# Attention and ternary feed-forward block on one core: token scales, weight steps, the transition and the last tile in another order, and the down projection three tiles behind

## The chip, the cores and the metric

The kernel runs on one core of a Trainium2 chip. The metric is the device time of one execution in microseconds (us). Engines are named as in the profile: PE (matrix products), PEld (its weight loads), DVE (vector), ACT (activations), POOL (general), SP (a queue that only issues transfers here). Each engine runs its own instructions in the order in which they are written; a semaphore holds an instruction until another engine or a transfer has done its part.

## The reference

The input x has 8 batches of 256 tokens with 256 features; a context has 64 keys per batch. Of the helpers only the quantisers are written out here.

```python
def _act_quant(x):
    scale = 127.0 / jnp.clip(jnp.max(jnp.abs(x), axis=-1, keepdims=True), 0.0001, None)
    y = jnp.clip(jnp.round(x * scale), -128, 127) / scale
def _ternary_quant(w):
    s = jnp.mean(jnp.abs(w))
    wq = jnp.round(jnp.tanh(w / (s + EPS))) * jnp.arctanh(s)
def _linear_bit(x, w, g):
    return jnp.einsum('bsd,od->bso', _act_quant(_rmsnorm(x, g)), _ternary_quant(w))

x = x + xattn(layernorm(x), ctx_512, Wq, Wkv_expand, Wout)   # 16 heads, causal mask, softmax
z = layernorm(x)
h = silu(_linear_bit(z, w1, g1)) * _linear_bit(z, w2, g2)    # 1024 hidden features
out = x + _linear_bit(h, w3, g3)
```

## The kernel before

The order of every engine is written out by hand; there is no scheduler. A batch b is 256 tokens, that is two tiles of 128 tokens (t = 0, 1); a tile of the second part is T = 2b + t, 0 to 15.

**First part.** After the loads, iteration j (0 to 6) overlaps batches j - 1, j and j + 1. For batch j + 1 PE makes the scores in the PSUM tile `wide`, DVE takes their maxima (`maximum`, tile `max_part`) and splits them (`split_maxima`), PE transposes them, DVE copies them (`maxT`), PE subtracts them, ACT takes the exponentials (`exponentials`, tile `probs`, two instructions, one for each t), POOL adds the halves of each row (`half_sums`, two instructions), and DVE ends the row sums (`sums`). For batch j PE transposes and weighs (`weigh`), DVE divides (`divide`, tile `attnT`) and PE projects (`project`). For batch j - 1 DVE adds the residual (`residual`), measures it (`measure_sum`, `aggregate_sum`), applies gains (`centre_gain`, tile `u`) and takes the maximum per token (`token_max`). `measure` and `aggregate` do the first layer norm's statistics of later batches inside iterations 0, 1 and 3.

**Token scales.** From the statistics POOL makes a factor per token (`factor`, tile `fb_a`, and `fb_127a` = 127 times it), and from it and the maximum the tile `m_x` (`token_scales`). DVE takes a reciprocal (`token_recip`), POOL multiplies (`token_quant_scales`, tile `qs_x`), ACT quantises the batch (`quantise`, tile `q_x`), and SP transposes it by DMA (`tokens_T`, tile `xqT`). In iterations 2 to 6 ACT quantises batch j - 2.

**Weight steps.** The three weights are made ternary in iterations 2 to 5: ACT takes the tanh, POOL issues a casting DMA (`ternary`), and POOL works out arctanh of the means in many instructions on three columns (`series_start`, `series_end`, `series_range`, `log_branch`).

**Second part.** For each tile PE makes two products (`up(T, 0)` into `wide[:, 0:1024]`, `up(T, 1)` into the other half), ACT applies silu (`silu`), DVE multiplies (`gated`, tile `hh`), POOL multiplies by the gain (`gained`, line 522, tile `c_h` in `w_in`), ACT sums the squares (`square`), POOL works out a bound (`scales`), DVE takes the maximum (`hidden_max`) and the scales (`hidden_scale`), ACT quantises (`quantise_hidden`, tile `q_h`), SP transposes it by DMA (`hidden_T`, tile `hT`, two buffers), PE makes the output product (`down`), and DVE adds the residual (`finish`), which SP stores. PE runs `down(T - 2)` behind `up(T + 1, 1)` and `up(T + 2, 0)`; in T = 1 to 7 three idle products on ones stand ahead of them (`fill(3)`). Batch 7's attention is ended between these tiles, and batches 6 and 7 are quantised there. The last two tiles are transposed on PE. The last tile's gain product is done by DVE (line 1160).

## Time and profile before

| what | value |
|---|---|
| median of 2 runs | 174.3 us (172.17 and 176.42) |
| profiled execution, its own time | 173.52 us |
| its span, first to last instruction | 171.5 us |
| mean granted TensorE clock, as a share of full speed | 0.99 |
| busy share of the span: PE, DVE, ACT, POOL | 84%, 81%, 77%, 71% |

The span and the execution's own time differ by 2.0 us that lie outside the instructions. Busy shares are means over a first part in which one batch passes through all engines in a chain, and a second part in which tiles follow one another in a pipeline, so they name no bound; each part has to be read by itself.

### The profile page before, as it was taken

The page shows a single profiled execution, that of the slowest core. Times are in us where ns is not written, and L with a number is a line of the kernel's source. Part 1 is how long each engine was busy: PE and PEld are TensorE (multiplying, and loading weights), DVE is VectorE, ACT ScalarE, POOL GpSimd, SP SyncE. Part 2 cuts the span into 40 slices and gives each one's busy share as a digit, 9 for nine tenths or more (in the row PEclk, how much of TensorE's full clock was granted, in tenths as well). Part 3 has the DMA queues.
Part 4 walks back from the last instruction along what each step waited for, and adds up shares of the span by engine and source line. Part 5 has one row for each costly group of instructions (what it writes and reads, how often), then busy time and mean ns, then how long its engine had stood idle before and what let it go on. Part 6 is the DMA issues. An engine that isn't in the chain of part 4 may idle for free.

```text
span 171.5 us, 3053 instructions
## 1 busy us (share of the span) xinstructions
PE 143.5 (84%) x966; PEld 97.4 (57%) x972; DVE 139.8 (81%) x276; ACT 132.4 (77%) x195; POOL 121.2 (71%) x214
## 2 busy tenths in 40 slices
PE   7898989979899898995995979867799639889472
PEld 7775866747577475673673747445465325454351
DVE  0446787999979979769797779999988977899982
ACT  2023998585696996967999997989979984999770
POOL 8440935819266695887738879999999997899720
PEclk9999999999999999999999999999999996999999
DMA  5999994000003320330230021262744564445612
GB/s 155 283 393 384 376 362 160 0 6 2 0 2 61 126 52 9 126 61 22 100 63 4 14 47 28 42 119 48 152 109 121 111 137 92 90 96 121 153 43 85
DMA packets 31983, 18.67 MB, mean 109 GB/s; under 512 B 23840, under 2 KB 30304, under 8 KB 31968
## 3 DMA queue, kind: packets, MB, share of 16 engines
q1 hardware_dynamic: 30992, 16.39, 35.8%
q0 software_dynamic: 432, 1.57, 2.5%
q10 hardware_dynamic: 544, 0.52, 1.1%
q8 instruction: 8, 0.13, 0.3%
q14 instruction: 7, 0.06, 0.1%
HBM read 9.04 MB, written 2.10 MB: 65 GB/s over the span
## 4 chain that ended last, share of the span: by engine, by line
DVE 28%; PE 24%; POOL 23%; issue 10%; ACT 7%; DMA 6%; SPq 1%; POOLq 0%; DVEq 0%; ACTq 0%
POOL w_in L522 7%; DVE max_part L1002 7%; PE bank L585 7%; POOL half_sum L379 6%; DVE c_max L1167 5%; DVE hh L1155 4%; PE bank L661 3%; PE wide L604 3%; DMA ctxT<-in_ctxT 3%; DMA hT<-q_h 3%; DVE row_sum L1021 3%; PE bank L652 2%; PE wide L747 2%; POOL r_h L529 2%; DVE fb_bn L1040 2%
## 5 line engine op out<-in xcount | busy, mean ns | idle before, releaser
L522 POOL TENSOR_TENSOR w_in<-hh,g3b 128x1024 f32<-128x1024 f32 x15 | 35.4, 2363 | 0.9 <-DVE hh L1155 0.9
L747 PE MATMUL wide<-wT,xqT 128*128 128x512 bf16 x122 | 31.4, 392 | 3.1 <-DVE hh L1155 2.7
L379 POOL TENSOR_TENSOR half_sum<-probs 128x512 f32<-128x512 f32 x16 | 20.0, 1272 | 17.7 <-ACT probs L845 17.4
L825 ACT COPY probsT<-bank 128x512 f32<-128x512 f32 x32 | 17.3, 597 | 8.3 <-PE bank L561 8.2
L780 PE MATMUL bank<-wT,hT 128*128 128x256 bf16 x112 | 15.0, 278 | 8.5 <-DMA hT<-q_h 8.4
L747 PEld LDWEIGHTS wide<-wT,xqT 128*128 128x128 f16 x128 | 12.2, 100 | 16.1 <-issue 3.2
L923 ACT ACTIVATE w_in<-wide,dq_x 128x1024 f32<-128x1024 f32 x16 | 17.6, 1102 | 4.1 <-PE wide L747 4.1
L1155 DVE TENSOR_TENSOR hh<-w_in,wide 128x1024 f32<-128x1024 f32 x16 | 19.4, 1211 | 1.4 <-PE wide L747 1.4
L1167 DVE TENSOR_REDUCE c_max<-w_in 128x1 f32<-128x1024 f32 x16 | 19.4, 1214 | 1.0 <-POOL w_in L522 0.9
L1002 DVE TENSOR_REDUCE max_part<-wide 128x16 f32<-128x1024 f32 x16 | 18.7, 1213 | 0.9 <-PE wide L604 0.8
L929 ACT ACTIVATE sq_junk<-hh,root_x 128x1024 bf16<-128x1024 f32 x16 | 18.3, 1141 | 1.4 <-DVE hh L1155 1.4
L780 PEld LDWEIGHTS bank<-wT,hT 128*128 128x128 f16 x112 | 10.5, 100 | 15.3 <-DMA hT<-q_h 12.9
L845 ACT ACTIVATE probs<-wide,ln_rstd 128x1024 f32<-128x1024 f32 x16 | 17.0, 1115 | 1.2 <-PE wide L620 1.2
L585 PE MATMUL bank<-xT,wqT 128*128 128x256 f32 x64 | 17.6, 402 | 0.0
L941 ACT ACTIVATE q_h<-w_in,qs_h 128x1024 f16<-128x1024 f32 x14 | 16.0, 1143 | 1.2 <-DVE qs_h L1176 1.1
L661 PE MATMUL bank<-woutT,attnT 128*128 128x256 f32 x64 | 15.6, 386 | 0.8 <-DVE attnT L1029 0.8
L561 PE MATMUL bank<-ident,probs 128*128 128x128 f32 x128 | 15.8, 277 | 0.0
L604 PE MATMUL wide<-k_diag,qT 64*128 64x256 f32 x128 | 15.8, 378 | 0.0
L561 PEld LDWEIGHTS bank<-ident,probs 128*128 128x128 f32 x128 | 13.8, 141 | 2.8 <-issue 2.3
L1021 DVE TENSOR_REDUCE row_sum<-half_sum 128x32 f32<-128x1024 f32 x8 | 9.7, 1216 | 5.8 <-POOL half_sum L379 5.7
L585 PEld LDWEIGHTS bank<-xT,wqT 128*128 128x128 f32 x64 | 11.0, 189 | 5.4 <-issue 4.5
L661 PEld LDWEIGHTS bank<-woutT,attnT 128*128 128x128 f32 x64 | 11.5, 190 | 3.7 <-DVE attnT L1029 2.2
(142 smaller groups left out, 294.4 us busy)
## 6 DMA issues: line engine op xcount, KB each, us to landing
out<-y SPq DMA_DIRECT2D x16, 128.0 KB, 2.0
wT<-w_int POOLq DMA_DIRECT2D x3, 512.0 KB, 3.0
w_in<-in_w1T SPq DMA_DIRECT2D x1, 1024.0 KB, 7.7
xT<-in_xT SPq DMA_DIRECT2D x1, 1024.0 KB, 11.5
x_sb<-in_x SPq DMA_DIRECT2D x1, 1024.0 KB, 12.9
w_in<-in_w2T SPq DMA_DIRECT2D x1, 1024.0 KB, 15.9
w_in<-in_w3T SPq DMA_DIRECT2D x1, 1024.0 KB, 15.2
x_sb<-in_x SPq DMA_DIRECT2D x2, 256.0 KB, 5.4
```

What stands on the lines that cost most here:

```text
L379: last = g.tensor_tensor(out=half_sum[:, t, :, :], in0=e[:, :, 0, :], in1=e[:, :, 1, :], op=ALU.add)
L522: g.tensor_tensor(out=c_h[:, t, :], in0=hh[:, t, :], in1=g3b[:], op=ALU.mult).then_inc(c_ready, 1)
L561: return nc.tensor.matmul(out, in_, ident[0:n, 0:n], is_transpose=True, start=True, stop=True)
L585: last = nc.tensor.matmul(bank5[:, oc * S:(oc + 1) * S], wqT[:, kc, oc * P:(oc + 1) * P], xT[:, kc, b * S:(b + 1) * S], start=(kc == 0), s ...
L604: last = nc.tensor.matmul(wide[:, n:n + PR * SK], qT[rows, c, t * P:(t + 1) * P], k_diag[rows, b % 2, c, :, :], start=(t == 1 and c == 0), ...
L661: last = nc.tensor.matmul(bank4[:, t * D:(t + 1) * D], attnT[:, c, t * P:(t + 1) * P], woutT[:, c, :], start=(c == 0), stop=(c == DC - 1))
L747: last = nc.tensor.matmul(wide[:, (w * 2 + n) * 512:(w * 2 + n + 1) * 512], xqT[:, T, w * DC + c, :], wT[:, cols:cols + 512], start=(c == ...
L780: last = nc.tensor.matmul(down_bank(T), h, w_cols[:, n, :], start=(n == 0), stop=(n == HC - 1))
L929: a.activation(sq_junk[:, t, :], hh[:, t, :], ACT.Square, scale=root_x[:, b, t, 1:2], accum_out=sum_sq[:, t:t + 1]).then_inc(sq_ready, 1)
L1002: v.tensor_reduce(out=max_part[:, 2 * t:2 * t + 2, 0, :], in_=by_head(wide, t).rearrange("p (g n) k -> p g n k", g=2), op=ALU.max, axis=AX ...
L1155: v.tensor_tensor(hh[:, t, :], gate[:, t, :], wide[:, H:2 * H], ALU.mult).then_inc(hh_ready, 1)
L1167: v.tensor_reduce(out=c_max[:, t:t + 1], in_=c_h[:, t, :], op=ALU.max, axis=AX.X, apply_absolute_value=True).then_inc(cm_ready, 1)
```

## The change

Token scales: `fb_127a` is gone. The multiplication that makes `qs_x` moves from POOL to DVE (one `scalar_tensor_tensor` behind the reciprocal, in `token_quant_scales`), and stands in iteration j for batch j - 1, ahead of `sums(j + 1)` and of the `measure` of iterations 1 and 3. On POOL `factor(j - 1)` goes ahead of the two `half_sums` and `token_scales(j - 1)` between them. ACT quantises batch j - 1 at the end of iteration j (1 to 5) in place of batch j - 2 behind the exponentials.

On DVE, iteration 1, from the gains of batch 0 to the residual (`BN_STATS` and `BN_AGGR` on `ln_bn` and `ln_mv` are `measure` and `aggregate`). Before:

```order
L1053 SCALAR_TENSOR_TENSOR u<-x_sb,fb_mv,g 128x512 x2
L1060 TENSOR_REDUCE u_max<-u 128x4
L1029 TENSOR_TENSOR attnT<-bank,recipT 128x512
L984 BN_STATS ln_bn<-x_sb 128x6 x2
L989 BN_AGGR ln_mv<-ln_bn 128x2 x2
L1021 TENSOR_REDUCE row_sum<-half_sum 128x32
```

On DVE at the same place, after:

```order
L1068 TENSOR_REDUCE u_max<-u 128x4
L1037 TENSOR_TENSOR attnT<-bank,recipT 128x512
L1073 RECIPROCAL rm_x<-m_x 128x4
L1076 SCALAR_TENSOR_TENSOR qs_x<-rm_x,fb_a 128x4
L992 BN_STATS ln_bn<-x_sb 128x6 x2
L997 BN_AGGR ln_mv<-ln_bn 128x2 x2
L1029 TENSOR_REDUCE row_sum<-half_sum 128x32
```

Two small instructions, the first of which waits for POOL's `m_x`, now stand between the division and the statistics, with the row sums behind them.

On POOL, iteration 4, from the cast of the second weight to the half sums (`w_tmp` is the weight series, `ln_ve` and `ln_rstd` the layer norm of batches 6 and 7, `um_x` and `m_x` the token scales). Before:

```order
L403 TENSOR_TENSOR qs_x<-rm_x,fb_127a 128x4
L470 DMA wT<-w_int 128x2048
L437 TENSOR_TENSOR w_tmp<-w_tmp 128x3
L438 TENSOR_SCALAR w_tmp<-w_tmp 128x3
L437 TENSOR_TENSOR w_tmp<-w_tmp 128x3
L438 TENSOR_SCALAR w_tmp<-w_tmp 128x3
L437 TENSOR_TENSOR w_tmp<-w_tmp 128x3
L438 TENSOR_SCALAR w_tmp<-w_tmp 128x3
L448 TENSOR_TENSOR w_tmp<-w_tmp,w_s 128x3
L379 TENSOR_TENSOR half_sum<-probs 128x512 x2
```

On POOL at the same place, after:

```order
L470 DMA wT<-w_int 128x2048
L379 TENSOR_SCALAR ln_ve<-ln_mv 128x4
L381 TENSOR_TENSOR ln_rstd<-ln_ve,neg_half 128x4
L439 TENSOR_TENSOR w_tmp<-w_tmp 128x3
L440 TENSOR_SCALAR w_tmp<-w_tmp 128x3
L395 TENSOR_SCALAR fb_ve<-fb_mv 128x2
L398 TENSOR_TENSOR fb_a<-fb_ve,neg_half 128x2
L390 TENSOR_TENSOR half_sum<-probs 128x512
L403 TENSOR_TENSOR um_x<-u_max,fb_a 128x4
L407 TENSOR_SCALAR m_x<-um_x 128x4
L390 TENSOR_TENSOR half_sum<-probs 128x512
```

The wait for DVE's reciprocal (`qs_x`) and five of the seven series steps have left the front of the half sums; the token scales stand between the two halves.

Transition and second part: `up(0, 0)` goes ahead of `project(6)`; DVE does `gated(0)` behind the statistics and gains of batch 6; attention of batch 7 is spread over T = 1 to 3; the idle products become one each in T = 2 to 4; `down` follows three tiles behind up to tile 10 and two behind from there, with three `hT` buffers. On PE, from the first tiles of the second part to the first `down` (`wT,hT`), before:

```order
L652 MATMUL bank<-probsT,v_pair 32x256 x8
L747 MATMUL wide<-wT,xqT 128x512 x4
L661 MATMUL bank<-woutT,attnT 128x256 x4
L747 MATMUL wide<-wT,xqT 128x512 x4
L570 MATMUL bank<-ones 128x128 x3
L747 MATMUL wide<-wT,xqT 128x512 x8
L570 MATMUL bank<-ones 128x128 x3
L747 MATMUL wide<-wT,xqT 128x512 x8
L780 MATMUL bank<-wT,hT 128x256 x8
```

On PE at the same place, after:

```order
L719 MATMUL wide<-wT,xqT 128x512 x12
L652 MATMUL bank<-probsT,v_pair 32x256 x8
L719 MATMUL wide<-wT,xqT 128x512 x4
L567 MATMUL bank<-ones 128x128
L719 MATMUL wide<-wT,xqT 128x512 x8
L661 MATMUL bank<-woutT,attnT 128x256 x4
L567 MATMUL bank<-ones 128x128
L719 MATMUL wide<-wT,xqT 128x512 x8
L787 MATMUL bank<-wT,hT 128x256 x8
```

The first `down` has one more tile of `up` products ahead of it, the attention of batch 7 comes later, and the idle products are fewer. The core of the diff (the POOL and DVE orders shown above are left out where they say the same):

```diff
-        hT = sb("hT", [P, 2, HC, P], fp16)
+        hT = sb("hT", [P, 3, HC, P], fp16)
+        SPLIT = 5 * H // 8
                 def hidden_T(T, t):
                     sp.wait_ge(qh_ready, T + 1)
-                    need(sp, down_done, T - 1)
-                    sp.dma_start_transpose(hT[:, t, :, :], q_h[:, t, :]).then_inc(hT_landed[t], 16)
+                    need(sp, down_done, T - 2)
+                    sp.dma_start_transpose(hT[:, T % 3, :, :], q_h[:, t, :]).then_inc(hT_landed[t], 16)
...
-                for T in range(NT + 2):
-                    if T == 2:
+                for T in range(NT + 3):
+                    if T == 3:
                         tokens_T(6)
-                    if T == 6:
+                    if T == 9:
                         tokens_T(7)
...
-                keep_warm(2)
-                value_of(0)
-                value_of(1)
                 pe.wait_ge(wqT_set, 1)
...
                 subtract_maxima(0)
+                value_of(0)
+                value_of(1)
...
-                    if live_tile(T - 2):
+                    if live_tile(T - 3) and T <= NT - 3:
+                        down(T - 3, 1 - t)
+                    if live_tile(T - 2) and T >= NT - 3:
                         down(T - 2, t)
...
+                def token_quant_scales(b):
                     need(dve, mx_ready, b + 1)
                     v.reciprocal(rm_x[:, b, :, :], m_x[:, b, :, :]).then_inc(rmx_ready, 1)
+                    need(dve, b_a, b + 1)
+                    need(dve, rmx_ready, b + 1)
+                    v.scalar_tensor_tensor(out=qs_x[:, b, :, :], in0=rm_x[:, b, :, :], scalar=127 * HALF_STEP,
+                                           in1=fb_a[:, b, :].unsqueeze(2).to_broadcast([P, TB, 2]), op0=ALU.mult,
+                                           op1=ALU.mult).then_inc(qsx_ready, 1)
...
                 def gained(T, t):
                     need(dve, hh_ready, T + 1)
-                    v.tensor_tensor(c_h[:, t, :], hh[:, t, :], g3b[:], ALU.mult).then_inc(last_c_ready, 1)
+                    v.tensor_tensor(c_h[:, t, SPLIT:H], hh[:, t, SPLIT:H], g3b[:, SPLIT:H],
+                                    ALU.mult).then_inc(last_c_ready, 1)
```

The last tile's gain product is thus shared: POOL takes 640 of its 1024 columns and DVE 384.

## Rows read from the trace of the kernel before

**Rows 1.** Windows: length, busy us of PE, PEld, DVE, ACT, POOL; clock, DMA, GB/s.

```profile
31.78:87.08 55.30, 49.92 (x375) 35.28 (x373) 48.33 (x97) 44.41 (x70) 37.49 (x70) 1.00 0.18 48
95.92:102.70 6.78, 5.80 (x48) 3.59 (x47) 5.73 (x11) 6.38 (x13) 5.08 (x15) 1.00 0.20 39
102.70:142.80 40.10, 31.67 (x184) 18.99 (x185) 35.45 (x65) 35.18 (x51) 37.35 (x56) 0.98 0.46 95
```

**Rows 2.** Timeline of DVE, iterations 4 and 5: start, length, instruction, idle before.

```profile
74.16 1.22 DVE L1021 TENSOR_REDUCE row_sum<-half_sum 128x32 f32<-128x1024 f32 x1 [2.25 <-POOL half_sum L379]
...
76.22 2.35 DVE L1002 TENSOR_REDUCE max_part<-wide 128x16 f32<-128x1024 f32 x2
78.60 0.57 DVE L1008 TENSOR_TENSOR max_part<-max_part 128x32 f32<-128x32 f32 x1
...
80.33 0.19 DVE L1017 COPY maxT<-bank 128x64 f32<-128x64 f32 x1
```

**Rows 3.** Timeline of POOL, iterations 4 and 5.

```profile
71.61 2.51 POOL L379 TENSOR_TENSOR half_sum<-probs 128x512 f32<-128x512 f32 x2
...
78.52 0.61 POOL L360 TENSOR_TENSOR v_pair<-v_all,key_half 128x256 f32<-128x256 f32 x1
...
82.31 2.51 POOL L379 TENSOR_TENSOR half_sum<-probs 128x512 f32<-128x512 f32 x2 [1.01 <-ACT probs L845]
...
86.22 0.21 POOL L394 TENSOR_TENSOR um_x<-u_max,fb_a 128x4 f32<-128x4 f32 x1
...
86.83 0.61 POOL L360 TENSOR_TENSOR v_pair<-v_all,key_half 128x256 f32<-128x256 f32 x1
```

**Rows 4.** Timeline of ACT, iterations 5 and 6.

```profile
81.03 2.12 ACT L845 ACTIVATE probs<-wide,ln_rstd 128x1024 f32<-128x1024 f32 x2 [0.21 <-PE wide L620]
...
88.51 1.07 ACT L825 COPY probsT<-bank 128x512 f32<-128x512 f32 x2 [0.18 <-PE bank L561]
...
91.88 2.12 ACT L845 ACTIVATE probs<-wide,ln_rstd 128x1024 f32<-128x1024 f32 x2
```

**Rows 5.** Timeline of DVE, iteration 6 and the transition.

```profile
93.87 1.21 DVE L1060 TENSOR_REDUCE u_max<-u 128x4 f32<-128x1024 f32 x1
95.92 1.22 DVE L1021 TENSOR_REDUCE row_sum<-half_sum 128x32 f32<-128x1024 f32 x1 [0.85 <-POOL half_sum L379]
...
99.38 0.72 DVE L1040 BATCH_NORM_STATS2 fb_bn<-x_sb 128x6 f32<-128x256 f32 x2
...
100.42 1.42 DVE L1053 SCALAR_TENSOR_TENSOR u<-x_sb,fb_mv,g 128x512 f32<-128x512 f32 x2
```

**Rows 6.** Timeline of POOL, second part.

```profile
102.70 2.37 POOL L522 TENSOR_TENSOR w_in<-hh,g3b 128x1024 f32<-128x1024 f32 x1
...
112.65 0.65 POOL L403 TENSOR_TENSOR qs_x<-rm_x,fb_127a 128x4 f32<-128x4 f32 x1
...
143.66 2.36 POOL L522 TENSOR_TENSOR w_in<-hh,g3b 128x1024 f32<-128x1024 f32 x1 [0.91 <-DVE hh L1155]
...
150.87 2.36 POOL L522 TENSOR_TENSOR w_in<-hh,g3b 128x1024 f32<-128x1024 f32 x1
...
154.30 2.36 POOL L522 TENSOR_TENSOR w_in<-hh,g3b 128x1024 f32<-128x1024 f32 x1
...
162.28 1.65 POOL L529 TENSOR_TENSOR r_h<-ms_h,neg_half 128x1 f32<-128x1 f32 x1
```

**Rows 7.** Timeline of DVE, second part.

```profile
111.87 2.04 DVE L1053 SCALAR_TENSOR_TENSOR u<-x_sb,fb_mv,g 128x512 f32<-128x512 f32 x2
...
162.29 1.22 DVE L1160 TENSOR_TENSOR w_in<-hh,g3b 128x1024 f32<-128x1024 f32 x1
```

**Rows 8.** Timeline of PE, the longest stall of the second part.

```profile
139.84 1.05 PE L780 MATMUL bank<-wT,hT 128*128 128x256 bf16 x8 [3.04 <-DMA hT<-q_h]
140.72 3.24 PE L747 MATMUL wide<-wT,xqT 128*128 128x512 bf16 x8
```

**Rows 9.** Windows, around that stall (columns as in Rows 1).

```profile
140.00:144.00 4.00, 4.00 (x18) 1.93 (x17) 2.22 (x4) 1.10 (x2) 2.93 (x5) 0.64 0.62 147
```

**Rows 10.** Timeline of PE, the value products of batches 0 and 1.

```profile
7.05 1.03 PE L573 MATMUL bank<-wkvT,ctxT 64*128 64x256 f32 x4
```

More of the change, by code:

```diff
@@ L634, in probs_T @@
                     for c in range(2):
-                        if (t, c) == (1, 0):
+                        if (t, c) == (1, 0) and b < B - 1:
                             need(pe, res_done, b)
@@ L641, in probs_T @@
                             n = c * PR + i
[L642 removed]
+                            last = transpose(probs_bank(b, t, c)[:, i * P:(i + 1) * P],
                                              probs[:, t, n * P:(n + 1) * P])
@@ L705, in _, with up @@
                 pe.wait_ge(ident_set, 1)
+                def up(T, w):
+                    if w == 0:
+                        need(pe, xqT_landed[T // TB % 2], 16 * (T // TB // 2 + 1))
+                        need(pe, gate_ready, T)
+                    else:
+                        need(pe, hh_ready, T)
+                    if T == 0:
+                        pe.wait_ge(probs_ready, 2 * B - 1 + w)
+                        pe.wait_ge(tern_ld[w], 16)
+                    for n in range(H // 512):
+                        for c in range(DC):
+                            cols = w * WN + c * H + n * 512
+                            last = nc.tensor.matmul(wide[:, (w * 2 + n) * 512:(w * 2 + n + 1) * 512],
+                                                    xqT[:, T, w * DC + c, :], wT[:, cols:cols + 512],
+                                                    start=(c == 0), stop=(c == DC - 1))
+                    last.then_inc((up1_done, up2_done)[w], 1)
                 def iteration(j):
@@ L865, in quantise @@
                         act.wait_ge(xqT_landed[(b - 1) % 2], 16 * ((b - 1) // 2 + 1))
-                    for t in range(TB):
-                        for w in range(2):
-                            last = a.activation(q_x[:, t, w, :], u[:, b % 2, t, w, :], ACT.Identity,
-                                                scale=qs_x[:, b, t, w:w + 1])
-                        last.then_inc(qx_ready, 1)
+                    for w in range(2):
+                        last = a.activation(q_x[:, t, w, :], u[:, b % 2, t, w, :], ACT.Identity,
+                                            scale=qs_x[:, b, t, w:w + 1])
+                    last.then_inc(qx_ready, 1)
                 act.dma_start(wq_in[:], wqT_d.rearrange("(c p) o -> p c o", p=P)).then_inc(wq_ld, 16)
@@ L1201, in _ @@
                 centre_gain(6)
-                divide(7)
+                gated(0, 0)
                 token_max(6)
```

199 lines of the change are left out of this document (91 added, 108 removed).

## The prediction

> **What bounds the kernel now.** I read the busy time by stretch first, since the whole span is a mean over two different parts, then in each part the timeline of the engine that others wait for.
>
> Iterations 1 to 5 take 55.30 us, 11.06 each, and no engine is busy all through [rows 1]: the bound is a ring of dependences. Iteration 5 shows it. The maxima start on DVE at 76.22, the copy `maxT` at 80.33 [rows 2], ACT's exponentials at 81.03 [rows 4], POOL's two half sums at 82.31, for 2.51 us [rows 3], and behind them the row sums; from the row sums' start to the next maxima it is 2.06 us (74.16 to 76.22) [rows 2]. So 4.11 + 0.70 + 1.28 + 2.51 + 2.06, with about 0.2 of handing over, is one turn. POOL idled 1.01 us for ACT before the half sums of iteration 5, but none at all in iteration 4, where they start at 71.61 straight behind the series and leave DVE idle for 2.25 us [rows 2, 3].
>
> The transition goes from the row sums of batch 7 at 95.92 [rows 5] to POOL's first gain product at 102.70 [rows 6]: 6.78 us.
>
> In the second part POOL is the bound: 37.35 us busy of 40.10 from 102.70 on [rows 1], the rest being handovers, and 3.43 us a tile later (150.87 to 154.30) [rows 6]. PE waits often for the transposed tile, up to 3.04 us [rows 8], but POOL feels that only once, as 0.91 us at 143.66 [rows 6].
>
> **The change part by part.**
>
> *Start.* Two value products leave the chain ahead of the first query; with two others they are four records in 1.03 us [rows 10], so at most 0.9 us go. But the copies that read them on DVE, and the products behind them on PE, stay where they were, and iteration 0 ends on them. I take -0.1, with 0 and -0.9 as ends.
>
> *Iterations 1 to 5.* POOL's token scales (0.61 us, 86.22 to 86.83 [rows 3]) now stand between the halves and so in the ring. The ring without iteration 5's late split (0.57 us, where the next like it takes 0.19) is: 4.11 - 0.38 + 0.70 + 1.28 + 2.51 + 0.61 + 0.04 + 2.06 = 10.93 us. The series steps and the wait for DVE's reciprocal leave the front of the half sums; with the idle us of iteration 5 as a guide they find room, so iterations 3 and 4 come down to that ring too. In iterations 1 and 3 DVE has more to do: the new `scalar_tensor_tensor` comes once `m_x` is there, at 4.11 - 0.38 + 0.70 + 1.28 + 1.25 + 0.61 = 7.57 after the maxima's start; the pair takes some 0.5 (two instructions of 0.2 and their handover, an estimate from the short ones in rows 2), and behind it stand statistics like those of 99.38 to 100.42, 1.04 us [rows 5], before the row sums. That gives 9.1, against 8.86 when POOL is done.
>
> One unknown lies here: the new instruction reads two operands from SBUF while POOL is in the second half sum. The split at 78.60 also reads two, and lasts until POOL's `v_pair` of 78.52 + 0.61 = 79.13 has ended: 0.38 us more than the next one [rows 2, 3]. So a hold of 0 to the whole second half sum (1.25 us) is possible. I take the 0.38 of the nearest row, a small DVE instruction behind a POOL one: iterations 1 and 3 then have row sums at 7.57 + 0.5 + 0.38 + 1.04 = 9.49 and turn in 11.55; elsewhere it is hidden behind the half sum. Sum: 3 x 10.93 + 2 x 11.55 = 55.9, **+0.6** against 55.30; without hold 55.1 (-0.2).
>
> *Iteration 6.* The token scales of batch 5 wait for its maximum, which ends at 93.87 + 1.21 = 95.08 [rows 5], 3.20 after the exponentials' start [rows 4]; then 0.61, the second half 1.25 and 0.04: the row sums 5.10 after the exponentials, against 95.92 - 91.88 = 4.04 now. That is +1.06. ACT quantises one batch more before its copies of 88.51, which wait for PE only 0.18 us today [rows 4]; since the ring of iteration 5 itself is longer, I take +0.4 (0 to +0.9). Together **+1.45**.
>
> *Transition.* The quantising of batch 4 ahead of the first silu goes away, but silu is not what POOL waits for afterwards. DVE now does the statistics and gains first and `gated(0)` behind them: the same work without a reciprocal, ending where the gains end today, 100.42 + 1.42 = 101.84 [rows 5], less 0.1. POOL's first product starts then, 5.83 after the row sums in place of 6.78: **-0.95**.
>
> *Second part.* POOL loses two multiplications (0.61 to the next instruction at 112.65 [rows 6], some 0.2 the second time) and one scaling of some 0.25, and the stall of 0.91: 1.9 to 2.0 at best. What PE's other waits give back is nothing, since POOL ran on through them; the cover is DVE, which stays only a little ahead. Here the gains of batch 7 meet a POOL product, as they do today, when two instructions took 2.04 in place of 1.42 us [rows 5, 7]; now they come right behind a product's start. I take **-1.2** (0 to -1.9). The queue moves (tokens of batch 7 behind tile 9) cost nothing: their rows are needed three tiles later.
>
> *Last tile.* POOL's 640 columns take 640/1024 x 2.36 = 1.5 us and DVE's 384 0.45, in place of DVE's 1.22 at 162.29 [rows 7], which itself waited about a us for POOL's scales. Side by side the two parts would gain some 0.8. But 162.28 shows a POOL instruction of 0.57 stretched to 1.65 us while DVE's product ran [rows 6, 7], so I take them one behind the other: **-0.4**.
>
> The Trainium skill ("SBUF — State Buffer", section "SBUF: two separate sides") says of such meetings that DVE instructions with two SBUF inputs and GpSimd share one pair of ports as an exclusive lock, held for a whole instruction. By that rule the last tile is -0.4 as taken, and in the iterations the hold is the whole half sum; this is the first rival below, priced there from rows.
>
> Sum: -0.1 + 0.6 + 1.45 - 0.95 - 1.2 - 0.4 = -0.6 us. Against the profiled execution's 173.52 that is **172.9 us**; the median shown, 174.3, is of two runs that lie 4 us apart, one on either side.
>
> **The rivals.**
>
> 1. *The hold lasts for all of the half sum.* The stretched 1.65 us instruction speaks for it [rows 6]; that the one hold shown behind a POOL instruction was 0.38 does not decide, since that one had just 0.53 left to run. Then the pair ends at 8.82 + 0.25 in every iteration: iterations 4 and 5 turn in 11.2, 2 (with 0.4 of weight means behind it) in 11.55, 1 and 3 in 8.82 + 0.25 + 1.04 + 2.06 = 12.2. Sum 58.3, +3.0 in place of +0.6, and +0.25 in iteration 6: 172.9 + 2.65 = 175.5 us.
>
> 2. *All that is taken off POOL and the start arrives.* No hold (-0.2 in place of +0.6), start -0.9, iteration 6 +1.06, transition -0.95, second part -1.9, last tile -0.8: -3.7, so 169.8 us. POOL's unbroken run today speaks for it: it turns whatever it is spared into time. Against it speaks that DVE has the new instructions and waits for POOL in its own order.
>
> 3. *PE's clock falls.* Seven groups of three idle products become three single ones. After the stall of 3.04 us the granted clock is 0.64 over 140 to 144, a mix of 2.4 and 1.2 GHz, and eight `up` products take 3.24 us [rows 8, 9]; with its `down` (1.05 even at speed) a tile then needs 4.3 us or more, over POOL's 3.43. Without the idle products the gaps in tiles 1 to 7 grow; if one reaches the length of that stall, the clock is lower in the next tile. At 0.9 to 1.2 us a tile over the early tiles this is +5: 178 us. Against it: PE's busy share in the second part stays near 80% [rows 1], and tiles 8 and later have no idle products today and fall only at that one stall. The Trainium skill ("TensorE: Matmul & The Clock Gate", section "What's actually happening") says that the lower clock is the default and activity lifts it; by that rule the idle products are what keeps it up where the gaps are long, and the stall above agrees.
>
> 4. *The third buffer only moves the wait.* If SP's queue still holds the transposes back, the 0.91 us stays: 173.8 us, inside the forecast's range.
>
> **How the numbers follow.** I give the forecast (with the fourth) 0.38, the hold 0.24, the full gain 0.23, the clock 0.15. What a measurement of this kernel can tell from no change is about 2%, 3.5 us, so faster means below 170.0 and slower above 177.0. The full gain lies at that edge; nearly all of it and a little of the forecast's low side counts as faster, 0.25. The clock and the hold's upper side are slower, 0.18; the rest, 0.57, is the same. The range leaves out half of the clock's cases above and a part of the full gain below: 169.3 to 177.8 us; the forecast's own is 171 to 175.
>
> **What would show it.** In the new profile the maxima of iterations 1 and 3 should lie about 11.5 us ahead of the next, the others 10.9; over 12 is the first rival, with a long `qs_x` on DVE. The row sums of batch 7 should start about 1.9 us later than 95.92, POOL's first gain product about a us later than 102.70, and its last scales about where they are now. The start is wrong if the first maxima of iteration 1 come well before 31.7. PE should wait little for the transposed tile, and its clock should stay at 1.0 in all slices; a dip is the third rival. The prediction is wrong if POOL is not busy throughout the second part, since then some other wait has taken its place.

## The result and the profile after

The changed kernel takes 176.77 us (median of 11 runs, 175.65 to 177.94) against 174.95 us for the kernel before (10 runs, 171.9 to 176.56): a ratio of 1.024, 95% interval 1.019 to 1.030. So it is **slower, by about 2.4%**; whether by more than 2% the interval leaves open. The ratio goes by the quicker runs of each kernel alone, which is why it is larger than that of the medians: executions of the kernel before lay between 171.84 and 177.83 us in all, with a mean granted clock of PE of 0.994 or more in those below 173 us beside the experiments and of 0.971 in the longest. The profiled execution took 174.95 us, the quickest of its kind, with a span of 173.2 us against 171.5.

The windows of the changed kernel, five attention iterations, the transition, the second part up to the scales of tile 14, and the stretch of it where the clock falls (columns as in [rows 1]):

```profile
31.00:88.41 57.41, 50.62 (x381) 35.64 (x377) 53.08 (x102) 46.01 (x70) 38.62 (x64) 1.00 0.18 47
98.65:104.53 5.88, 3.29 (x24) 2.15 (x22) 5.74 (x11) 4.22 (x9) 2.36 (x5) 1.00 0.23 45
104.53:162.20 57.67, 44.15 (x248) 23.64 (x254) 53.62 (x97) 51.35 (x69) 52.93 (x72) 0.97 0.43 92
136.00:142.00 6.00, 4.51 (x17) 2.07 (x18) 5.89 (x10) 4.58 (x7) 5.51 (x11) 0.72 0.39 86
```

Iterations 1 to 5 are 57.41 us long where they were 55.30 [rows 1], and the transition 5.88 where it was 6.78. The fall to 0.72 is like the one in [rows 9]. How an iteration grew is seen on DVE, iteration 1 and then iteration 4 (start, length, instruction, idle before):

```profile
38.92 0.18 DVE L1073 RECIPROCAL rm_x<-m_x 128x4 f32<-128x4 f32 x1 [0.40 <-POOL m_x L407]
39.21 1.04 DVE L1076 SCALAR_TENSOR_TENSOR qs_x<-rm_x,fb_a 128x4 f32<-128x4 f32 x1
40.17 0.74 DVE L992 BATCH_NORM_STATS2 ln_bn<-x_sb 128x6 f32<-128x256 f32 x2
40.95 0.25 DVE L997 BATCH_NORM_AGGREGATE ln_mv<-ln_bn 128x2 f32<-128x6 f32 x2
41.11 1.19 DVE L1029 TENSOR_REDUCE row_sum<-half_sum 128x32 f32<-128x1024 f32 x1
...
74.30 1.05 DVE L1076 SCALAR_TENSOR_TENSOR qs_x<-rm_x,fb_a 128x4 f32<-128x4 f32 x1
75.37 1.22 DVE L1029 TENSOR_REDUCE row_sum<-half_sum 128x32 f32<-128x1024 f32 x1
```

and on POOL, iteration 1:

```profile
35.23 0.75 POOL L395 TENSOR_SCALAR fb_ve<-fb_mv 128x2 f32<-128x2 f32 x1 [3.31 <-DVE fb_mv L1053]
36.06 1.08 POOL L398 TENSOR_TENSOR fb_a<-fb_ve,neg_half 128x2 f32<-128x2 f32 x1
37.12 1.27 POOL L390 TENSOR_TENSOR half_sum<-probs 128x512 f32<-128x512 f32 x1
38.36 0.19 POOL L403 TENSOR_TENSOR um_x<-u_max,fb_a 128x4 f32<-128x4 f32 x1
38.65 0.24 POOL L407 TENSOR_SCALAR m_x<-um_x 128x4 f32<-128x4 f32 x1
38.96 1.27 POOL L390 TENSOR_TENSOR half_sum<-probs 128x512 f32<-128x512 f32 x1
```

The product `qs_x` reads four numbers of each tensor per partition and takes 1.04 us: it starts 0.25 us behind POOL's second half sum (38.96) and ends with it (40.23). This is the hold. In iteration 4 nothing is lost by that, since the row sums behind it need that half sum anyway. In iterations 1 and 3 the statistics of a later batch stand between the two, 0.94 us, and start only when the hold ends. The other direction is in the POOL rows: `fb_ve` and `fb_a` fall together with DVE's gains and take 0.75 and 1.08 us; in iteration 1 the first half sum starts straight behind them, so they now stand in the ring.

The end of the transition and the last tile on POOL (idle in brackets):

```profile
96.73 0.20 POOL L403 TENSOR_TENSOR um_x<-u_max,fb_a 128x4 f32<-128x4 f32 x1 [0.73 <-DVE u_max L1068]
...
104.53 2.37 POOL L522 TENSOR_TENSOR w_in<-hh,g3b 128x1024 f32<-128x1024 f32 x1 [0.63 <-DVE hh L1168]
...
162.00 0.20 POOL L535 TENSOR_TENSOR bound_h<-r_h,bound_x 128x2 f32<-128x2 f32 x1
162.99 1.54 POOL L522 TENSOR_TENSOR w_in<-hh,g3b 128x640 f32<-128x640 f32 x1 [0.79 <-DVE hh L1168]
```

and what kept `hh` of tile 15 back, on DVE:

```profile
160.26 0.47 DVE L1198 SCALAR_TENSOR_TENSOR y<-bank,dq_h,x_sb 128x256 f32<-128x256 f32 x1
161.30 0.48 DVE L1198 SCALAR_TENSOR_TENSOR y<-bank,dq_h,x_sb 128x256 f32<-128x256 f32 x1 [0.56 <-DMA out<-y]
161.70 1.21 DVE L1168 TENSOR_TENSOR hh<-w_in,wide 128x1024 f32<-128x1024 f32 x1
...
165.16 1.22 DVE L1180 TENSOR_REDUCE c_max<-w_in 128x1 f32<-128x1024 f32 x1
```

And PE's groups on the two pages (busy us, mean ns, then idle time ahead of them and what ended most of it). The `down` products before:

```profile
L780 PE MATMUL bank<-wT,hT 128*128 128x256 bf16 x112 | 15.0, 278 | 8.5 <-DMA hT<-q_h 8.4
```

the `up` and the `down` products after:

```profile
L719 PE MATMUL wide<-wT,xqT 128*128 128x512 bf16 x122 | 32.6, 395 | 13.2 <-DVE hh L1168 9.8
L787 PE MATMUL bank<-wT,hT 128*128 128x256 bf16 x112 | 14.6, 274 | 1.4 <-DMA hT<-q_h 1.3
```

What PE waits for in the second part is mostly DVE's `hh` now, no longer the transposed tile [rows 8]. Two of these waits are long, 2.63 us at 125.06 behind DVE's gains of batch 7, which take 2.66 us there, and 1.97 us behind the held product of batch 7; at this one the clock falls. DVE and PE:

```profile
134.65 1.26 DVE L1076 SCALAR_TENSOR_TENSOR qs_x<-rm_x,fb_a 128x4 f32<-128x4 f32 x1
```

```profile
137.49 3.53 PE L719 MATMUL wide<-wT,xqT 128*128 128x512 bf16 x8 [1.97 <-DVE hh L1168]
```

In the tail, two `finish` instructions stand ahead of the last gate product, and the second waits 0.56 us until its output buffer has been stored. POOL, which before waited for `hh` only once in the second part [rows 6], idles 0.79 us there. From the end of the scales of tile 14 to the last maximum it is 2.96 us (162.20 to 165.16), against 2.33 before.

By the marks of the prediction, after less before, in the two profiled executions:

| term | forecast | measured |
|---|---|---|
| start (first maximum of iteration 1: 31.00, was 31.78) | -0.1 | -0.78 |
| iterations 1 to 5 | +0.6 | +2.11 |
| iteration 6 (to the row sums of batch 7: 10.24, was 8.84) | +1.45 | +1.40 |
| transition | -0.95 | -0.90 |
| second part, to the scales of tile 14 (57.67, was 58.51) | -1.2 | -0.84 |
| last tile and what follows | -0.4 | +0.71 |
| span | -0.6 | +1.7 |

### The profile page after: what moved, and what is told of

The parts are those of the page before. It is cut to its first block, busy times and chain, and to the rows that moved or that the text cites. A ratio compares the mean times of both kernels' runs of the same rounds, so it can differ in the third digit from the quotient of the medians.

```text
span 173.2 us, 2986 instructions
## 1 busy us (share of the span) xinstructions
PE 139.7 (81%) x926; PEld 92.6 (53%) x932; DVE 146.5 (85%) x284; ACT 132.9 (77%) x195; POOL 121.4 (70%) x199
## 4 chain that ended last, share of the span: by engine, by line
DVE 37%; PE 23%; issue 15%; ACT 11%; POOL 10%; DMA 1%; SPq 1%; DVEq 0%; POOLq 0%; ACTq 0%
DVE max_part L1010 5%; DVE c_max L1180 5%; DVE hh L1168 5%; PE bank L582 4%; DVE row_sum L1029 3%; DVE qs_x L1076 3%; PE wide L601 3%; POOL w_in L522 3%; ACT probsT L832 3%; DVE fb_bn L1048 2%; PE bank L558 2%; PE wide L562 2%; POOL fb_a L398 2%; PE bank L570 2%; PE wide L719 2%
## 5 line engine op out<-in xcount | busy, mean ns | idle before, releaser
L719 PE MATMUL wide<-wT,xqT 128*128 128x512 bf16 x122 | 32.6, 395 | 13.2 <-DVE hh L1168 9.8
L522 POOL TENSOR_TENSOR w_in<-hh,g3b 128x1024 f32<-128x1024 f32 (+1 forms) x16 | 37.0, 2314 | 2.4 <-DVE hh L1168 2.2
L719 PEld LDWEIGHTS wide<-wT,xqT 128*128 128x128 f16 x128 | 11.3, 100 | 29.3 <-DVE hh L1168 12.2
L395 POOL TENSOR_SCALAR fb_ve<-fb_mv 128x2 f32<-128x2 f32 x8 | 5.5, 688 | 18.5 <-DVE fb_mv L1053 18.4
L558 PE MATMUL bank<-ident,probs 128*128 128x128 f32 x128 | 16.6, 278 | 1.3 <-ACT probsT L832 1.3
L874 ACT ACTIVATE q_x<-u,qs_x 128x256 f16<-128x256 f32 x32 | 13.7, 494 | 0.6 <-DVE qs_x L1076 0.6
```

Of the source, the lines that this page charges most:

```text
L522: g.tensor_tensor(out=c_h[:, t, cols], in0=hh[:, t, cols], in1=g3b[:, cols], op=ALU.mult).then_inc(c_ready, 1)
L558: return nc.tensor.matmul(out, in_, ident[0:n, 0:n], is_transpose=True, start=True, stop=True)
L719: last = nc.tensor.matmul(wide[:, (w * 2 + n) * 512:(w * 2 + n + 1) * 512], xqT[:, T, w * DC + c, :], wT[:, cols:cols + 512], start=(c == ...
```

## The experiments

In some of the expectations "batch 1 to batch 7" and "six iterations" stand for the 57.4 us above, which run from batch 2 and are five iterations. The last maximum is the start of DVE's `c_max` of tile 15.

**The token scale by instructions of one tensor input.** The changed kernel with

```diff
-v.scalar_tensor_tensor(out=qs_x[:, b], in0=rm_x[:, b], scalar=127 * HALF_STEP, in1=fb_a[:, b]..., op0=mult, op1=mult)
+for t in range(TB):
+    last = v.tensor_scalar(qs_x[:, b, t], rm_x[:, b, t], 127 * HALF_STEP, fb_a[:, b, t:t + 1], mult, mult)
```

> The changed kernel, with the token scale qs_x made by two VectorE instructions that read one SBUF tensor and a scalar per partition, in place of the one that reads two tensors and stood 1.04 us beside GpSimd's second half sum. Theory (the hold is the loss of the attention loop): each of the two takes under 0.3 us, the first maximum of batch 1 to that of batch 7 falls from 57.4 us to 55.3 to 56.0, and the whole time by 1.4 to 2.1 us, to about 175.0. Rival (GpSimd's new order is the loss: its second half sum ends later, whatever VectorE does): the two instructions are short, but the row sums wait for the half sum instead, and the time falls by less than 0.5 us.

Measured: 184.35 us (183.28 to 184.40), 1.068 of before (1.062 to 1.074). Neither theory. Timeline of DVE in iteration 1:

```profile
39.73 0.18 DVE L1073 RECIPROCAL rm_x<-m_x 128x4 f32<-128x4 f32 x1 [0.39 <-POOL m_x L407]
40.01 2.06 DVE L1077 TENSOR_SCALAR qs_x<-rm_x,fb_a 128x2 f32<-128x2 f32 x2
41.98 0.74 DVE L992 BATCH_NORM_STATS2 ln_bn<-x_sb 128x6 f32<-128x256 f32 x2
```

POOL at the same time:

```profile
39.77 1.27 POOL L390 TENSOR_TENSOR half_sum<-probs 128x512 f32<-128x512 f32 x1
41.00 1.04 POOL L359 TENSOR_TENSOR k_diag<-kT,head_in 128x512 f32<-128x512 f32 x1
42.00 0.61 POOL L371 TENSOR_TENSOR v_pair<-v_all,key_half 128x256 f32<-128x256 f32 x1
```

The two instructions take 2.06 us: the first ends with the half sum, the second with `k_diag`. So the hold is there, but not for the reason I had given it: two tensor inputs are not needed for it, and each held instruction pays the POOL instruction that runs at its start. The statistics behind are not held: there are two of them, the first starts 0.02 us before `v_pair` and the second inside it, and together they take 0.74 us as elsewhere. (The reciprocal starts 0.04 us before the half sum and tells nothing.) The Trainium skill ("SBUF — State Buffer", section "Who interferes with whom") says that `tensor_scalar` can enter a mode that takes the port pair shared with GpSimd, while an instruction with one SBUF input outside those modes does not contend; the trace agrees. Iterations 1 to 5 came to 62.22 us, with a fall of the clock inside iteration 3 (0.5 of full speed from 60.8 to 64.2 us) and a mean clock of 0.959 over the run.

**The attention loop as before.** The changed kernel with half sums, factor, token scales, quantisation, norms and weight series in the old places (the diff undone there, on POOL, DVE and ACT), but for the last instruction of the series, `small`, which stands in iteration 4 in place of 5.

> The changed kernel with the attention loop's order of before (half sums whole and ahead of the factor, token scales behind them and on GpSimd one iteration later, quantisation one iteration later, norms and weight series where they were); start, transition, second part and last tile stay changed. Theory (the loop's new order alone made the kernel slower; what is left is a gain of some 1 us): six iterations 55.3 us again, iteration 6 1 to 1.4 us shorter, transition up to 0.9 us longer than in the changed kernel, the whole time 173.5 to 174.3, 0.6 to 1.3 us below the kernel before. Rival (the second part costs as well, by the waits for stores and the held centred product): no better than the kernel before, 174.8 to 175.5.

Measured: 178.76 us (178.07 to 181.16), 1.036 (1.028 to 1.043). Iterations 1 to 3 were those of before within 0.02 us, iteration 4 took 11.82, and iteration 5 took 13.81 beside a fallen clock (window of this kernel):

```profile
80.00:86.00 6.00, 5.80 (x27) 3.06 (x28) 3.95 (x7) 4.13 (x7) 3.95 (x7) 0.50 0.27 94
```

So this kernel tells nothing on the attention order alone. All four of its runs had a mean clock of 0.952 or less.

**The same with `small` in its place, and three output buffers.**

```diff
-y = sb("y", [P, 2, D])
+y = sb("y", [P, 3, D])          # stored[T % 3], y[:, T % 3, :]
```

> The changed kernel with the attention loop's order exactly that of before (the earlier try had the last steps of the weight series one iteration early) and three output buffers. Theory (the attention loop's order is what the change lost, and the last tiles lose by the stores): batch 2 to batch 7 in 55.3 us, iteration 6 in 8.8, first gain product to last hidden maximum 59.5 to 60.3 us where the clock holds, the whole time 172.5 to 174.0. Rival (TensorE's granted clock falls in the attention loop again, as in the earlier try, so that the order is not the only cause): an iteration of over 12 us beside a granted clock below 0.9, and the time above 176.

Measured: 174.51 us (173.54 to 175.98; the kernel before, measured beside it, 171.96 to 176.67), above the 172.5 to 174.0 expected. The attention loop is that of before, as expected: 10.79, 10.92, 11.21, 11.49, 10.85, iteration 6 8.86, and the clock stays up there (window of this kernel):

```profile
75.00:86.00 11.00, 9.08 (x71) 6.39 (x69) 9.76 (x19) 8.85 (x16) 8.54 (x15) 1.00 0.21 63
```

It falls later, to 0.81 and 0.84 over 100 to 105 and 105 to 110, and the second part is 62.13 us to the last maximum. The attention order alone thus gives back 2.1 + 1.4 us, of which the transition takes 0.7 (6.56 us for 5.88); the time is some 2 us below the changed kernel's.

**Three output buffers alone.**

> The changed kernel with three output buffers y in place of two, so that the last finishes do not wait for stores three tiles back. Theory (the 0.85 and 0.56 us that two finishes wait for stores delay the last gate product and all behind it): from the end of the scales of tile 14 to the last maximum 2.3 us instead of 3.0, the whole time 0.6 to 1.0 us lower than the changed kernel's. Rival (the last tiles are bound by ScalarE or TensorE, and the waiting VectorE had slack): below 0.2 us.

Measured: 174.69 us (173.56 to 176.76), 1.011 (1.000 to 1.022). That is some 2 us below the changed kernel, more than expected, but the tail did not give it: in the profiled execution, the longest of the four (176.76 us), it is 2.93 us. The other three, with mean clocks of 0.988 to 0.999, left no trace, so where they gained isn't shown. DVE of the profiled one:

```profile
162.59 0.48 DVE L1198 SCALAR_TENSOR_TENSOR y<-bank,dq_h,x_sb 128x256 f32<-128x256 f32 x1 [0.77 <-PE bank L787]
163.52 1.22 DVE L1168 TENSOR_TENSOR hh<-w_in,wide 128x1024 f32<-128x1024 f32 x1 [0.45 <-PE wide L719]
```

The wait for the store is gone, and in its place the second finish waits for its `down` product. What delays the last gate product here is that this finish stands ahead of it; the buffer is only one of the things it may wait for. (In the kernel above, with the attention order of before, its `down` product had come in time, and the tail was 1.94 us.)

**The start alone**, on the kernel before.

```diff
-keep_warm(2)
...
-value_of(0); value_of(1)     # ahead of the first query
+value_of(0); value_of(1)     # behind subtract_maxima(0)
```

> The kernel before with the start's edit alone: no two warming products ahead of the key products, and the value products of batches 0 and 1 behind the subtraction of the maxima. Theory (the first query is earlier, and all behind it comes along): first maximum of batch 1 0.7 to 0.9 us earlier, and the whole time 0.6 to 0.9 us lower than before. Rival (loads and the values take it back): the first maximum is earlier, but that of batch 7 less than 0.3 us, the time within 0.3 us.

Measured: 174.61 us (172.35 to 175.25), 1.009 (0.996 to 1.021): no difference is shown. First maximum of iteration 1 at 31.95, of iteration 6 at 87.22, where before has 31.78 and 87.08; the rival comes nearer. What moves is seen one step earlier. In the twelve traces with the new start the very first maximum, that of batch 0, comes at 10.17 to 11.36 us, in the two with the old one at 12.05 and 11.87. But from there to the maximum of batch 1 it is 9.57 us in each of the twelve and 9.22 in the two, and to that of batch 2 another 11.02 or 11.03 for 10.51: 0.86 us is given back every time. What is left at the first maximum of iteration 1 is 30.77 to 31.95, median 31.13, for 31.78 and 31.60; that first gain differs from execution to execution, and more can't be said.

**The token scale behind the row sums**, quantisation one iteration later.

```diff
-if j >= 1: token_quant_scales(j - 1)      # behind divide
 ...
 sums(j + 1)
+if j >= 1: token_quant_scales(j - 1)
```

> The changed kernel, with the token scale's reciprocal and product on VectorE moved behind the row sums and their reciprocal of the same iteration, and quantisation one iteration later, where it was before. Theory (the product held by GpSimd's second half sum stands ahead of measure and the row sums in iterations 1 and 3; where nothing stands between them the row sums wait for that half sum anyway): iterations 1 and 3 fall from 12.15 and 12.22 us to 11.3 to 11.8, iterations 4 and 5 stay at 10.97 within 0.2, and the first maximum of batch 2 to that of batch 7 falls from 57.4 to 55.8 to 56.8 us. Rival (GpSimd's second half sum, which ends later than before, is the whole loss): all iterations within 0.3 us of the changed kernel's.

Measured: 177.51 us (177.45 to 177.93), the sum 57.07: a miss. Iterations 1 and 3 came as expected, 11.70 and 11.35 us, but 4 and 5 rose to 11.34 and 11.35. DVE of this kernel, iteration 3:

```profile
63.01 1.22 DVE L1029 TENSOR_REDUCE row_sum<-half_sum 128x32 f32<-128x1024 f32 x1 [0.85 <-POOL half_sum L390]
...
64.53 0.12 DVE L1073 RECIPROCAL rm_x<-m_x 128x4 f32<-128x4 f32 x1
64.76 0.16 DVE L1076 SCALAR_TENSOR_TENSOR qs_x<-rm_x,fb_a 128x4 f32<-128x4 f32 x1
```

and POOL's second half sum there:

```profile
61.70 1.27 POOL L390 TENSOR_TENSOR half_sum<-probs 128x512 f32<-128x512 f32 x1
```

`qs_x` is 0.16 us with no POOL product beside it, and the row sums start when the half sum ends. But the pair now stands between the row sums and the next maxima, 0.4 us in every iteration, and that eats the gain.

**Half sums first again**, the token scale still on DVE but in the next iteration.

```diff
-factor(j - 1); half_sums(j + 1, 0); token_scales(j - 1); half_sums(j + 1, 1)
+half_sums(j + 1, 0); half_sums(j + 1, 1); factor(j - 1); token_scales(j - 1)
 # DVE: token_quant_scales(j - 2) behind split_maxima(j + 1); ACT: quantise(j - 2)
```

> The changed kernel with GpSimd's factor and token scales behind both half sums, as before, and VectorE's reciprocal and product of the token scales in the next iteration behind the split of the maxima, quantisation in the next iteration too; the token scale stays VectorE's. Theory (the instructions put ahead of and between the half sums cost what the held product did not): iterations 1 to 5 sum to 55.3 within 0.5 us, iteration 6 to 8.8 to 9.4 us, and the time is lower than with the scales behind the sums. Rival (the token scale on VectorE costs by itself wherever it stands): the sum stays above 56.3 us.

Measured: 175.75 us (174.48 to 175.92). The attention loop is better than both kernels' and than I had expected: 54.13 us, iteration 6 8.60, POOL's first gain product at 99.62 (102.70 before, 104.53 changed). POOL, iteration 3:

```profile
58.65 2.52 POOL L390 TENSOR_TENSOR half_sum<-probs 128x512 f32<-128x512 f32 x2 [2.54 <-ACT probs L851]
61.25 0.19 POOL L395 TENSOR_SCALAR fb_ve<-fb_mv 128x2 f32<-128x2 f32 x1
61.53 0.72 POOL L398 TENSOR_TENSOR fb_a<-fb_ve,neg_half 128x2 f32<-128x2 f32 x1
```

These two kernels beside the first two, from an iteration's first maximum to its row sums, in us, take the loss apart:

| iteration | 1 | 2 | 3 | 4 | 5 |
|---|---|---|---|---|---|
| before | 8.55 | 8.61 | 9.14 | 9.44 | 8.64 |
| changed | 10.11 | 9.06 | 10.19 | 8.90 | 8.90 |
| scales behind the sums | 9.27 | 8.90 | 8.92 | 8.90 | 8.91 |
| halves first | 8.54 | 8.60 | 8.65 | 8.65 | 8.64 |

Between the second and third lines lie 0.84 + 0.16 + 1.27 = 2.27 us, all of it in the iterations in which something stands between the held product and the row sums. Not all of it is the product's: this run moves the quantisation too, and in iteration 3 of the changed kernel ACT quantises ahead of the copies (54.23 to 55.92), so that the first half sum starts 6.19 us behind the first maximum there and 5.77 here. That is 0.42 of the 1.27; the share of the product and its hold is 1.85 us. Between the third and fourth lies what was put ahead of and between the half sums, 0.73 and four times 0.25 to 0.30: 1.82 us. The changed series and norms gain 0.5 and 0.8 in iterations 3 and 4 (first line against fourth). The rest of an iteration, row sums to next maxima, is 2.03 to 2.07 us in the changed kernel and 2.06 to 2.31 before, which gives 0.7 us back.

The gain at 99.62 was lost again at once. ACT of this kernel at the transition:

```profile
98.10 1.70 ACT L873 ACTIVATE q_x<-u,qs_x 128x256 f16<-128x256 f32 x4 [2.16 <-DMA xqT<-q_x]
```

PE behind it:

```profile
100.33 0.66 PE L557 MATMUL bank<-ident,probs 128*128 128x128 f32 x4 [2.78 <-ACT probsT L831]
```

and the windows of these stretches:

```profile
96.00:102.00 6.00, 2.12 (x12) 1.24 (x12) 4.60 (x9) 3.90 (x8) 4.38 (x5) 1.00 0.40 77
102.00:106.00 4.00, 3.67 (x12) 1.52 (x13) 1.30 (x2) 2.87 (x6) 1.99 (x8) 0.62 0.08 15
```

Quantised late, batch 5 waits for the transfer of batch 4; ACT's copies stand behind it, PE idles for 3.9 of 6 us, and the clock is 0.62 after that, a mix of full and half speed. The second part is 63.57 us to the last maximum, against 60.63.

**More idle products**, in the changed kernel three a tile in tiles 2 to 7, in the kernel before on to tile 12.

> The changed kernel with three idle products a tile in tiles 2 to 7 in place of one in tiles 2 to 4. Theory (the granted clock falls in the second part because TensorE waits there longer; more idle products keep it): granted clock 1.0 from 105 to 150 us, first gain product to last hidden maximum 59.5 to 60.3 us in place of 60.6, the time 0.3 to 1.5 us lower. Rival (the clock falls in spite of them, or the products stand in the way of the weight products): the clock still falls at one place or more, and the stage is 60.6 us or longer.

> The kernel before with its three idle products a tile carried on to tile 12, so that its clock need not fall at 140 us, where the profile of before has 0.66. Theory (that fall is what spreads the times of the kernel before, and it costs some 1 to 2 us where it comes): times at the lower end of those of before, 171.5 to 172.7, and from the first gain product to the last hidden maximum 59.0 to 59.9 us in place of 60.84. Rival (the products delay weight products and the clock falls elsewhere): 174 to 176 us.

Measured: 178.12 us (176.50 to 178.81) and 176.16 us (173.59 to 176.34; before, measured beside it, 171.92 to 177.83): neither is quicker, and both are misses. In the first the clock is 1.0 in all of the second part, which takes 57.49 us to the scales of tile 14 in place of 57.67 and 60.46 to the last maximum (forecast up to 60.3), and falls in iteration 6, ahead of any of them. In the second it falls at 80 and at 142 us all the same, and the stage takes 62.33. There a `down` waits 3.21 us for its transfer, and the idle products stand behind it in PE's order, so they fill nothing of that gap. In time they buy nothing; whether they keep the clock up is taken up below.

**The changed kernel mended:** halves first; batches 4 and 5 quantised early as in the change; three output buffers; the finish of tile 11 behind the scales of tile 14, off the last gate product's path. And the same with three idle products.

```diff
+if 2 <= j < B - 2: token_quant_scales(j - 2)       # DVE, behind split_maxima
+if j >= B - 3: token_quant_scales(j - 1)           # behind sums
-if live_tile(T - 3) and T >= NT - 2 and not last_tile(T): finish(T - 3, ...)
+if last_tile(T): finish(T - 4, ...); gained(T, t)
```

> The changed kernel with four of its orders mended: half sums first and the held product in the next iteration (as in the run with the halves first), quantisation of batches 4 and 5 early again so that ScalarE does not wait for the transfer at the transition, three output buffers, and the finish of tile 11 moved from ahead of the last gate product to behind the scales of tile 14. Theory (attention 54.1, iteration 6 8.6 to 9.2, transition 5.9 us; no clock fall at the transition; the last tiles 0.7 to 1.0 us shorter): first gain product at 99.0 to 100.2 us, from there to the last hidden maximum 59.3 to 60.5 us, the time 171.0 to 172.5 us. Rival (with earlier work the second part still loses to the granted clock, the idle products being too few): the stage takes over 61.5 us beside a granted clock below 0.9, the time 173 to 175 us.

> The same with three idle products a tile in tiles 2 to 7 in place of one in tiles 2 to 4. Theory of the clock (too few idle products let it fall): granted clock 1.0 from the first gain product to 150 us, that stage 59.3 to 60.3 us, the time below that of the kernel without them by 0.5 us or more where that one's clock falls. Rival (VectorE, ScalarE and GpSimd, each over 0.85 busy there, set the stage, and the clock only moves slack): the two kernels within 0.3 us.

Measured: 171.41 us (170.56 to 171.45) and 171.74 us (171.54 to 172.74), every run of the first below every run of before beside it (171.92 to 177.83). The attention loop is a miss at its end, iteration 5 11.58 us with DVE's pair behind the row sums, where it waits for `m_x`, and the first gain product only at 101.67. That the time still lies in the expected range is partly luck. The window from there to the last maximum, without the further idle products:

```profile
101.67:160.84 59.17, 44.45 (x261) 24.40 (x266) 56.45 (x103) 53.78 (x74) 54.77 (x74) 1.00 0.45 96
```

and with them:

```profile
102.41:161.60 59.19, 47.31 (x290) 28.04 (x296) 56.46 (x102) 53.78 (x74) 54.82 (x74) 1.00 0.46 96
```

With 2.9 us more of PE's time in idle products the stage has the same length: at full clock it isn't PE that sets it; DVE, ACT and POOL are busy for 91 to 95% of it. PE's wait for `hh` behind the held product is there too, but the clock stays up (PE of the kernel without them):

```profile
134.37 1.90 PE L718 MATMUL wide<-wT,xqT 128*128 128x512 bf16 x8 [1.96 <-DVE hh L1172]
```

From the scales of tile 14 to the last maximum it is 1.95 us. The two parts of the last gain product, on POOL and on DVE:

```profile
158.84 1.54 POOL L521 TENSOR_TENSOR w_in<-hh,g3b 128x640 f32<-128x640 f32 x1
```

```profile
159.98 0.82 DVE L1177 TENSOR_TENSOR w_in<-hh,g3b 128x384 f32<-128x384 f32 x1
```

DVE's part starts within POOL's, is 0.82 us long where the changed kernel has 0.55, and ends 0.42 us behind it: nearly one behind the other, as the prediction took it. POOL has no idle time ahead of its part.

**Mended, with batch 5 quantised late**, behind the copies that PE waits for; the loop of the halves-first run.

```diff
 silu(0, 0, 0)
-quantise(5, 0); quantise(5, 1)
 ...
 recip_T_copy(7)
+quantise(5, 0); quantise(5, 1)
```

> The mended kernel without its extra idle products, with VectorE's token scale of every attention iteration in the next one behind the split of the maxima (as in the run with the halves first, whose first gain product came at 99.6 us) and the quantisation of batch 5 behind the transposed row-sum copies of the transition, so that ScalarE's wait for the transfer of batch 4 stands in front of nothing that TensorE needs. Theory (what kept the halves-first run from its gain were that wait, the clock fall behind it and the last tiles): iteration 5 10.8 us, iteration 6 8.6, first gain product at 99.5 to 100.3 us, 59.2 to 60.2 us from there, the time 169.0 to 170.8. Rival (quantising later only moves the wait into the second part, where ScalarE is 0.87 busy, or the clock falls at the transition): the time 171.3 us or more, no better than the kernel with the early quantisation.

Measured: **169.88 us** (six runs, 169.43 to 170.45), 0.984 of before (0.977 to 0.992): quicker, but not shown to be so by 2%; it is below every run of either kernel, and every mark came as expected, iteration 5 at 10.78 and iteration 6 at 8.61 us. Its windows: iterations 1 to 5, the transition, and from there to the last maximum:

```profile
31.18:85.31 54.13, 50.16 (x375) 35.30 (x373) 48.80 (x100) 44.13 (x70) 33.28 (x59) 1.00 0.18 49
93.92:100.03 6.11, 4.63 (x31) 2.97 (x30) 5.89 (x13) 5.06 (x10) 3.81 (x9) 1.00 0.22 43
100.03:160.20 60.17, 45.72 (x262) 24.53 (x262) 56.23 (x102) 55.39 (x78) 54.90 (x74) 0.97 0.46 99
```

The first gain product comes at 100.03; of the 1.6 us won on the mended kernel the second part takes back 1.0, with 1.6 us more on ACT and a mean clock of 0.97.

## Why the prediction was wrong

I forecast 172.9 us, -0.6, and the kernel went the other way; the first rival, 175.5, names what happened in the attention loop.

*The step that failed* is "I take the 0.38 of the nearest row" for the hold of the new product. It lasts until the POOL instruction beside it ends: the product takes 1.04 or 1.05 us in each of iterations 1 to 6 and 0.16 where POOL runs nothing beside it, so the hold is 0.88. I had taken the row's length for the size of the hold, though I saw that there POOL had just 0.53 us left to run; the row showed a rule, not a price. In the two iterations that pay for it this is twice 0.50, 1.0 us of the 1.5 by which this term was short. The other 0.5 is what the ring's sum had wrong or left out. `m_x` is done 7.89 and 7.95 us behind the maximum in iterations 1 and 3 in place of 7.57, behind the held `fb_a` in the first and behind ACT's early quantisation in the second, and the weight means in iteration 2 cost 0.2. The hold of `fb_ve` and `fb_a` by DVE's gains, which the transition of before shows (0.75 and 1.12 us at 100.47 and 101.31), I did not carry over to the factor's new place. Where nothing stands behind the product the sum was right: iterations 4 and 5 turn in 10.97 (forecast 10.93).

*The last tile* is the other failed term: -0.4 forecast, +0.71 measured with what follows it. The working knew only the product's split. That the change puts a second finish ahead of the last gate product, and that this waits for a store or a `down`, was in the order and not in the sum. Where it doesn't wait or stands elsewhere, the split gives what I had taken: 1.94 or 1.95 us in four kernels, 2.33 before.

*Iteration 6 and the transition* were right (+1.40 for +1.45, -0.90 for -0.95). *The second part* gave -0.84 for -1.2. POOL's stall of 0.91 us is not gone but is one of 0.79 at another place (129.49), behind DVE's work for batch 7, whose gains now take 2.66 us (2.04 in [rows 7]); and the clock fell over 137.6 to 141.0. At full clock the stage is 57.2 to 57.5 us in three kernels, so -1.0 to -1.3 against the profiled 58.51, which has a fall of its own. DVE is as busy there as POOL now: 53.62 us and 52.93 of 57.67. *The start* was -0.78 for -0.1. The reason I gave for the small number, that iteration 0 ends on what stayed in place, fits the 0.86 us given back; the -0.78 is what this one execution had left, in another it was +0.17.

*The rivals.* The first has the iterations 1 and 3 (12.2 for 12.15 and 12.22), but 11.2 for 4 and 5, where the hold costs nothing. That its 175.5 lies near the profiled 174.95 is chance: its loop is 0.9 us too long, and the last tile and the start are off by more than a us and by 0.7 in opposite directions. The fourth is half right: PE and POOL wait for `hh` where they waited for the transposed tile, though the stage is shorter all the same.

The third, the clock, stays open. The clock falls in the second part in both profiled executions, and where it fell at its start, behind a stall, the part was 2.9 us longer (63.57 for 60.63 us). But the halves-first run's stall, ACT's wait for a transfer, isn't the only way to it: the kernel with three output buffers alone has a fall at 105.3 us without that wait. The idle products, which the rival made the cause, aren't shown to be it: behind the first of them the clock falls within the second part in six of the nine traces with the changed kernel's few, in neither of the two with more, and in all three with the order of before, at 139.9 to 141.8 us; too few to decide. What the change added is the waits. Each of the seven falls in those six traces begins within 0.8 us of the end of a wait of PE for `hh`, of 1.97 to 2.40 us; the traces with the order of before have none above 1.0 us, and the clock falls there at the end of a wait for a transfer (3.04 to 3.21 us) or behind it. But a wait doesn't decide either: the same 1.96 or 1.97 us behind the held product of batch 7 went with a fall in three of nine traces, the changed kernel's among them, and without one in six, the mended kernel's among them. What is shown is that where the clock stays up, more of them change nothing (59.17 and 59.19 us).

Why the clock falls in one execution and not in another stays open, and so does the rest of the 2.4%: the two profiled spans differ by 1.7 us, but that of before has a fall of its own, and three other executions of it with clocks of 0.994 to 1.0 have spans of 169.8 to 170.7.

## What to carry to other kernels

Place a small DVE instruction by what POOL runs beside it, not by its own length: ask what POOL instruction it meets, how long that still has to run, and what stands behind it on DVE; here the same product is 0.16 or 1.04 us, and the 1.04 costs time only where something stands between it and the row sums. Work put between the two halves of a reduction stands in the ring even where both engines have idle time elsewhere. And when work is made to run later, look at the end, where here two delayed pieces came ahead of the last tile.

## What the runs showed of the hardware

- Two `tensor_scalar` instructions with one tensor input in a row, each 128x2, took 2.06 us beside a 1.27 us half sum and the 1.04 us product behind it: the first ended with the one, the second with the other. Two statistics beside `v_pair` kept their 0.74 us.
- The hold works both ways: `fb_ve` of 128x2 on POOL takes 0.19 us alone and 0.68 to 0.75 beside DVE's gains, `fb_a` 0.72 and 1.08 to 1.12.
- PE waited 1.96 or 1.97 us for `hh` behind the held product of batch 7 in nine traces. In three of them the granted clock fell to half of full speed there and the eight `up` products took 3.15 to 3.54 us; in six it stayed full and they took 1.90.
- The kernel with one short POOL instruction an iteration earlier had a clock of 0.50 over 80 to 86 us; that the instruction caused it isn't shown, since in the kernel before with more idle products it fell at 80.3 us without that.
